# State space weights prepared behind the queries of both attentions; the first gating and a residual sum moved

## The diff under test

In the attentions, GpSimd waits for the queries (`q_ready`) before its helpers, in `a0g` too, and the residual sum of `a0l` moves behind that wait. The preparation of the state space weights is cut in two: `begin` (clipping, scaling, the constant row, the first half of B and a first part of C) as a tail of `a0g`, behind the splitting; `finish` (the rest, and the decay) in `a0l`. ScalarE's exponentials of the decay no longer wait. In the state space the residual sum goes from behind the first gating to the start of GpSimd's program, and the first gating from GpSimd to VectorE, between the last scan and the second gating.

```diff
--- before.py
+++ after.py
@@ -627,8 +627,11 @@
                 for t in range(NT):
                     pool.wait_ge(rms_var_ready, t + 1)
                     nc.gpsimd.tensor_tensor(rms[:, t:t + 1], var[:, t:t + 1], m.neg_half[:, 0:1], ALU.pow).then_inc(rms_ready, 1)
+            pool.wait_ge(q_ready, 1)
+            if local:
                 nc.gpsimd.tensor_tensor(base[:, :], m.X[:, :], m.H1[:, :], ALU.add).then_inc(base_ready, 1)
             gap.gpsimd(pool)
+            tail.gpsimd(pool)
             if local:
                 norm_power(nc, pool, m, xn)
     close_stage(m)
@@ -1138,46 +1141,42 @@
                 norm_power(nc, pool, m, xn)
     close_stage(m)
 
-def state_space_weights(nc, m):
+def state_space_weights(nc, m, part):
+
 
 
 
     I2, HALVES, S, GROUPS, BOUND = 96, 2, 8, 6, 5.0
     w = m.a1
-    clipped, exp_ready, row_ready = (signal(nc, m, "a1w_" + k) for k in ("clipped", "exp_ready", "row_ready"))
-
     both = (w.decay[:, 0, :], w.decay_rows)
     r = nothing(nc, m)
 
-    def scalar(act, *step):
-        act.wait_ge(clipped, 2)
-        for v in both:
-            last = nc.scalar.activation(v, v, ACT.Exp)
-        last.then_inc(exp_ready, 1)
-
-    def sync(sp):
-        sp.wait_ge(row_ready, 1)
-        sp.dma_start(w.drive_w[I2 + 1:I2 + 2, :, :].rearrange("p c f -> p (c f)"), w.decay_rows).then_inc(w.row_written, 16)
-
-    def gpsimd(pool):
-
+    def drive(c):
+        nc.gpsimd.tensor_tensor(w.drive_w[0:I2, c, :].rearrange("p (i s) -> p i s", s=S),
+                                m.ident[0:I2, 0:I2].unsqueeze(2).to_broadcast([I2, I2, S]),
+                                w.b[:, c * S:(c + 1) * S].unsqueeze(1).to_broadcast([I2, I2, S]), ALU.mult)
+
+    def read(c, sign):
+        nc.gpsimd.tensor_tensor(w.read_w[:, sign, c, :, :], w.pick.rearrange("p (g i) -> p g i", g=GROUPS),
+                                (w.c_t, w.c_neg)[sign][:, c * GROUPS:(c + 1) * GROUPS].unsqueeze(2).to_broadcast([P, GROUPS, I2]), ALU.mult)
+
+    def begin(pool):
+
+        pool.wait_ge(m.loaded["a1"], m.total["a1"])
+        for v, log in zip(both, (w.alog, w.decay_rows)):
+            nc.gpsimd.tensor_scalar(v, log, -5.0, 0.0, ALU.max, ALU.min)
+        nc.gpsimd.tensor_scalar(w.b, w.b, 0.1, None, ALU.mult)
+        nc.gpsimd.tensor_scalar(w.c_neg, w.c_t, -1.0, None, ALU.mult)
         nc.gpsimd.drain()
         nc.gpsimd.memset(w.drive_w[I2:I2 + 1, :, :], -BOUND)
         nc.gpsimd.drain()
-        pool.wait_ge(m.loaded["a1"], m.total["a1"])
-        for v, log in zip(both, (w.alog, w.decay_rows)):
-            nc.gpsimd.tensor_scalar(v, log, -5.0, 0.0, ALU.max, ALU.min).then_inc(clipped, 1)
-        nc.gpsimd.drain()
-        nc.gpsimd.tensor_scalar(w.b, w.b, 0.1, None, ALU.mult)
-        nc.gpsimd.tensor_scalar(w.c_neg, w.c_t, -1.0, None, ALU.mult)
-        nc.gpsimd.drain()
-        for c in range(HALVES):
-            nc.gpsimd.tensor_tensor(w.drive_w[0:I2, c, :].rearrange("p (i s) -> p i s", s=S),
-                                    m.ident[0:I2, 0:I2].unsqueeze(2).to_broadcast([I2, I2, S]),
-                                    w.b[:, c * S:(c + 1) * S].unsqueeze(1).to_broadcast([I2, I2, S]), ALU.mult)
-            for sign, c_t in enumerate((w.c_t, w.c_neg)):
-                nc.gpsimd.tensor_tensor(w.read_w[:, sign, c, :, :], w.pick.rearrange("p (g i) -> p g i", g=GROUPS),
-                                        c_t[:, c * GROUPS:(c + 1) * GROUPS].unsqueeze(2).to_broadcast([P, GROUPS, I2]), ALU.mult)
+        drive(0)
+        read(0, 0)
+
+    def finish(pool):
+        drive(1)
+        for c, sign in ((0, 1), (1, 0), (1, 1)):
+            read(c, sign)
         pool.wait_ge(exp_ready, 1)
         for v, result, factor in zip(both, (w.decay[:, 1, :], w.decay_rows), (-1.0, BOUND)):
             nc.gpsimd.drain()
@@ -1188,8 +1187,20 @@
             last = nc.gpsimd.tensor_scalar(result, v, factor, None, ALU.mult)
         last.then_inc(row_ready, 1)
         nc.gpsimd.drain()
-    r.sync = sync
-    r.scalar, r.gpsimd = scalar, gpsimd
+
+    def scalar(act, *step):
+        for v in both:
+            last = nc.scalar.activation(v, v, ACT.Exp)
+        last.then_inc(exp_ready, 1)
+
+    def sync(sp):
+        sp.wait_ge(row_ready, 1)
+        sp.dma_start(w.drive_w[I2 + 1:I2 + 2, :, :].rearrange("p c f -> p (c f)"), w.decay_rows).then_inc(w.row_written, 16)
+    if part == 0:
+        r.gpsimd = begin
+    else:
+        exp_ready, row_ready = signal(nc, m, "a1w_exp_ready"), signal(nc, m, "a1w_row_ready")
+        r.gpsimd, r.scalar, r.sync = finish, scalar, sync
     return r
 
 def state_space(nc, m, tag, kinds, spare, loads=None):
@@ -1356,8 +1367,12 @@
                 if k + 1 < CHUNKS:
                     linear(k + 1)
                 clamp(k)
+            dve.wait_ge(y_moved, 1)
+            dve.wait_ge(gate_ready, 1)
+            nc.vector.tensor_scalar(gated[:, 0, :], gated[:, 0, :], BOUND, -BOUND, ALU.min, ALU.max)
+            nc.vector.drain()
+            nc.vector.tensor_tensor(gated[:, 0, :], gated[:, 0, :], gate[:, 0, :], ALU.mult).then_inc(first_gated, 1)
             dve.wait_ge(y_ready, 2)
-            dve.wait_ge(gate_ready, 1)
             nc.vector.tensor_scalar(gated[:, 1, :], ps_y(1), shift[:, 1:2], BOUND, ALU.add, ALU.min)
             nc.vector.drain()
             nc.vector.scalar_tensor_tensor(out=gated[:, 1, :], in0=gated[:, 1, :], scalar=-BOUND, in1=gate[:, 1, :], op0=ALU.max,
@@ -1381,17 +1396,12 @@
         @block.gpsimd
         def _(pool):
             nc.gpsimd.memset(clamp_coef[:, :, :, 1].rearrange("p r t -> p r t"), -1.0).then_inc(ones_ready, 1)
+            nc.gpsimd.tensor_tensor(base[:, :].rearrange("p (t d) -> p t d", t=NT), m.X[:, :].rearrange("p (t d) -> p t d", t=NT),
+                                    w.out_b.unsqueeze(1).to_broadcast([P, NT, D]), ALU.add).then_inc(base_ready, 1)
             pool.wait_ge(gates_moved, 1)
             for c in range(HALVES):
                 nc.gpsimd.tensor_scalar(gate[:, c, :], gate[:, c, :], BOUND, -BOUND, ALU.min, ALU.max).then_inc(gates_clipped, 1)
 
-            pool.wait_ge(y_moved, 1)
-            pool.wait_ge(gate_ready, 1)
-            nc.gpsimd.tensor_scalar(gated[:, 0, :], gated[:, 0, :], BOUND, -BOUND, ALU.min, ALU.max)
-            nc.gpsimd.drain()
-            nc.gpsimd.tensor_tensor(gated[:, 0, :], gated[:, 0, :], gate[:, 0, :], ALU.mult).then_inc(first_gated, 1)
-            nc.gpsimd.tensor_tensor(base[:, :].rearrange("p (t d) -> p t d", t=NT), m.X[:, :].rearrange("p (t d) -> p t d", t=NT),
-                                    w.out_b.unsqueeze(1).to_broadcast([P, NT, D]), ALU.add).then_inc(base_ready, 1)
             norm_power(nc, pool, m, on)
             spare.gpsimd(pool)
             norm_power(nc, pool, m, xn)
@@ -2179,8 +2189,8 @@
         start(nc, m)
         ffn_ternary(nc, m, "f0a", [(PLAIN, m.XN), (THEN_RMS, m.Z)], fold_latent, first=True,
                     loads=issue("m1_raw", "a1", "m1"))
-        grouped_attention(nc, m, "a0g", False, None, split_gated, nothing)
-        grouped_attention(nc, m, "a0l", True, [(TWICE, m.Z)], state_space_weights, nothing)
+        grouped_attention(nc, m, "a0g", False, None, split_gated, lambda nc, m: state_space_weights(nc, m, 0))
+        grouped_attention(nc, m, "a0l", True, [(TWICE, m.Z)], lambda nc, m: state_space_weights(nc, m, 1), nothing)
         ffn_ternary(nc, m, "f0b", [(PLAIN, m.XN)], nothing, loads=issue("m2_raw", "a2"))
         early.close()
         relative_memory = ExitStack()
```

## The computation

```python
# L0 attention: a global attention, then a local one; both
q, k = qk_norm(rope(q)), qk_norm(rope(k))          # 16 query heads of 8, 4 key heads
y = softmax(where(mask, q @ k.T / sqrt(8), -1e30)) @ v    # causal; the local one: 32 tokens back
x = x + merge(y) @ wo

# L1 attention: a state space, 192 channels x 8 states
x_ssm, gate = split(clip(layer_norm(x) @ W_in.T, -5.0, 5.0))
decay = clip(-exp(clip(A_log, -5.0, 0.0)), -2.0, -0.01) * 0.9
def step(h, x_t):                                  # over the 256 tokens
    h = clip(h * decay + x_t[:, :, None] * B * 0.1, -5.0, 5.0)
    return h, clip(einsum('bid,id->bi', h, C), -5.0, 5.0)
out = clip(ys * tanh(gate) @ W_out.T, -5.0, 5.0)
x = x + layer_norm(out)
```

## Baseline

| | |
|---|---|
| median of 3 runs (lowest to highest) | 385.58 us (383.46 to 385.64) |
| the profiled execution: time, span of its slowest core | 386.74 us, 385.0 us |
| spans of the 8 cores | 378.1 to 385.0 us |
| busy: PE, PEld, DVE, ACT, POOL | 87%, 75%, 52%, 40%, 17% |

### Its profile

How to read it: one execution, slowest core, us unless ns; L and a number is a source line. 1 busy time by engine, 2 the same in 40 slices (tenths; PEclk the granted TensorE clock), 3 DMA queues, 4 the chain that set the end, 5 groups by cost and what they waited for, 6 DMA issues and landing times. The chain is left out here.

```text
span 385.0 us, 6551 instructions; the slowest of 8 cores (378.1 to 385.0 us)
## 1 busy us (share of the span) xinstructions
PE 335.0 (87%) x2418; PEld 288.6 (75%) x2418; DVE 199.4 (52%) x590; ACT 152.3 (40%) x312; POOL 66.7 (17%) x81
## 2 busy tenths in 40 slices
PE   2797977498979989889999998999789998899976
PEld 2696657457879877568998996888689986876663
DVE  1857129512566539966663230566662247466065
ACT  3123820262327246524315445554235434113633
POOL 0012908601118710220010010000010020200010
PEclk9999989596999989999999999999999999976899
DMA  6393000000770000007000001544200000000000
GB/s 142 104 275 120 2 2 0 2 3 0 269 302 5 0 2 0 0 2 298 32 2 1 3 0 48 162 141 140 60 1 2 3 0 1 2 0 2 0 2 14
DMA packets 9320, 20.61 MB, mean 54 GB/s; under 512 B 1060, under 2 KB 7368, under 8 KB 8648
## 3 DMA queue, kind: packets, MB, share of 16 engines
q1 hardware_dynamic: 9288, 20.19, 16.3%
HBM read 16.90 MB, written 3.28 MB: 52 GB/s over the span
## 5 line engine op out<-in xcount | busy, mean ns | idle before, releaser
L81 PE MATMUL psum<-w_columns 128*128 128x128 f32 x592 | 88.6, 304 | 0.3 <-PEq L385 0.3
L81 PEld LDWEIGHTS psum<-w_columns 128*128 128x128 f32 x592 | 81.7, 217 | 2.5 <-issue 1.5
L117 POOL TENSOR_TENSOR a_xn_inv<-a_xn_var,w_columns 128x1 f32<-128x1 f32 x6 | 3.4, 571 | 88.0 <-DVE a_xn_var L108 88.0
L995 ACT ACTIVATE m2b_hid<-psum,w_columns 128x256 f32<-128x256 f32 x32 | 12.4, 478 | 11.4 <-PE psum L39 11.4
L995 ACT ACTIVATE m2a_hid<-psum,w_columns 128x256 f32<-128x256 f32 x32 | 12.4, 478 | 11.4 <-PE psum L39 11.4
L954 PE MATMUL psum<-w_m_w,m2a_hid 128*128 128x128 f32 x128 | 15.8, 277 | 0.5 <-ACT m2a_hid L995 0.5
L954 PE MATMUL psum<-w_m_w,m2b_hid 128*128 128x128 f32 x128 | 15.8, 277 | 0.5 <-ACT m2b_hid L995 0.5
L954 PEld LDWEIGHTS psum<-w_m_w,m2b_hid 128*128 128x128 f32 x128 | 14.9, 192 | 0.9 <-ACT m2b_hid L995 0.7
L954 PEld LDWEIGHTS psum<-w_m_w,m2a_hid 128*128 128x128 f32 x128 | 14.9, 192 | 0.9 <-ACT m2a_hid L995 0.7
L1345 DVE TENSOR_TENSOR_SCAN a_clamped<-a_clamp_coef,a_bounds 128x512 f32<-128x512 f32 x12 | 15.3, 1281 | 0.0
L1891 ACT ACTIVATE a_p<-a_p,a_nmax 128x256 f32<-128x256 f32 x16 | 8.0, 500 | 17.6 <-DVE a_nmax L1920 17.6
(11 more groups left out here) (600 smaller groups left out, 825.5 us busy)
## 6 DMA issues: line engine op xcount, KB each, us to landing
a_scratch<-a_pos SPq DMA_DIRECT2D x8, 384.0 KB, 2.5
shared<-in_m_w SPq DMA_DIRECT2D x1, 2048.0 KB, 10.0
w_m_w<-in_m_w SPq DMA_DIRECT2D x1, 2048.0 KB
a_shifted<-a_scratch SPq DMA_DIRECT2D x8, 256.0 KB, 2.7
shared<-in_m_up SPq DMA_DIRECT2D x1, 1792.0 KB, 9.4
w_a_w<-in_a_w SPq DMA_DIRECT2D x1, 1536.0 KB, 13.3
w_a_w_rel<-in_a_w_rel SPq DMA_DIRECT2D x1, 1024.0 KB, 6.3
w_a_w<-in_m_pick SPq DMA_DIRECT2D x1, 896.0 KB, 11.7
```

Source lines behind the costliest of these rows:

```text
L81: nc.tensor.matmul(m.psum[:, bank, 0:P], m.ident, m.ones, start=True, stop=True)
L995: last = nc.scalar.activation(hid[:, e % 2, c * SEQ:(c + 1) * SEQ], ps_up(e)[:, c * SEQ:(c + 1) * SEQ], ACT.Gelu, bias=m.m2_b1[:, e * C + ...
```

## Timing with the edit

The edit saved 2.6% of the run time.

| | before | after |
|---|---|---|
| median | 385.64 us (5 runs) | 376.14 us (5 runs) |
| ratio, 95% interval | | 0.9738 [0.9684, 0.9792] |
| profiled execution: time, slowest core's span | 386.74 us, 385.0 us | 375.4 us, 373.6 us |
| spans of the 8 cores | 378.1 to 385.0 us | 366.3 to 373.6 us |
| DVE, POOL busy | 199.4, 66.7 us | 190.3, 63.8 us |

A forecast was written before the change was run, and what follows sets the result against it. VectorE was taken to set the pace where the change acts, held up by GpSimd in the local attention. Terms 9.15 + 0.9 + 1.2 = 11.3 us off 385.58 us gave 374.3 us, range 371.5 to 378.5 us.

The forecast's parts named there:

- the main mechanism: Local attention: VectorE and GpSimd get in each other's way at the buffer memory; weights behind the queries bring 9.15 us back.
- the clock at the end of the local attention: Local attention's end, at clock 0.57: with no hole before, it may stay up, worth 0 to 2.4 us, taken as 1.2.
- all 9.15 us: Local attention, tiny scaling to first score: 14.15 us against 5.00 us in the global attention; the whole difference should go.
- the half clock of TensorE: Local attention: TensorE's clock of 0.5 behind the idle stretch, counted within the 9.15 us, without a size of its own.
- The comparison with the global attention: Global attention, same instruction to first score: 5.00 us, where nothing of GpSimd overlaps yet; used as the mark.
- The state space stage: Last two clamping scans give back 0.92 us; the gating, about 0.8 us, fits VectorE's 0.88 us wait: net 0.9 us.
- The split over both attentions: Moved work finds room: global GpSimd, 8 us idle, gets about 6 us; local GpSimd is free until the closing norm.
- the way named for the other side: Both attentions: evictions and normalisations behind the queries stretch equally, GpSimd closes late, about 387 us; slower by over 1%: 0.02.

## Looking back

### Why the prediction was right, and by how much its terms were off

The prediction said 374.3 us, 11.3 us less than before; measured were 376.1 us, and 10.1 us less by the ratio 0.9738, whose interval is 8.0 to 12.2 us. The direction, the main mechanism and the places were right. The total is too coarse to tell which term was off; the stages on the traces tell it: the clock at the end of the local attention was half of what was put down, and the reason given for it did not hold.

- The main cause of the measured gain is that GpSimd no longer works beside VectorE while the queries and keys of the local attention are made. GpSimd makes weights for a later stage there, in a stream of six large products. The prediction put the stretch from a tiny scaling on VectorE to the first score at 14.15 us against 5.00 us in the global attention, and expected all 9.15 us back. After the change it takes 5.00 us on every core. The 9.15 us were those of the slowest core; the mean over eight cores fell from 13.90 to 5.00 us, by 8.90 us. With GpSimd's wait for the queries taken out of the changed kernel, 381.01 us were measured, and the local attention took 34.21 instead of 28.90 us: a cast of 0.22 us then took 3.76 us. Although about half of GpSimd's work stayed in another stage, only 4.58 of the 9.89 us were kept.
- The prediction counted the half clock of TensorE as a part of these 9.15 us, caused by the hole, that is TensorE's idle stretch of 7.21 us while VectorE is held. That is right: with the stall kept and TensorE fed with unused matmuls, the scaling still took 5.15 us, but the clock stayed at 1.00 on all eight cores and the stretch fell to 11.86 us. Hence 6.86 us of held operations and 2.04 us of clock. The whole kernel did not gain by it (ratio 1.0013), since a later stage lengthened by 2 us for a reason that stays open.
- The comparison with the global attention was read as free of GpSimd. It isn't quite: GpSimd's splitting starts there at 37.90 us, inside the stretch from 35.47 to 40.47 us. VectorE had two short operations of the stretch left by then, 0.42 us each; they take 0.42 us too where the splitting starts later, as after the change. So the 5.00 us were a fair mark.
- The step that was off is the term for the clock at the end of the local attention, "0 to 2.4 us; I take 1.2", with the reason that without the hole the clock may stay up. From the first score to the stage's end the mean fell by 0.36 + 0.29 = 0.65 us. The dip had been read from one core, the slowest, and three of the eight had none there before the change, although they had the hole: their last part took 3.53 us, as at the full clock after. After the change, without the hole, five cores still took 4.2 to 4.8 us there. So the dip does not hang on the hole alone. Nor is its size fixed: with only the state space stage put back, the same local attention gained 1.16 us at this place instead of 0.65 us.
- The state space stage was put at 0.9 us and gave 1.0 us: the last two scans went from 3.32 to 2.31 us once GpSimd's gating and residual sum no longer ran beside them, and the gating, 0.7 us on VectorE, fitted into a wait of 0.88 us. With only this stage put back, it took 1.0 us more at either level of the clock.
- Not priced was 0.34 us at the start of the local attention, where the residual sum on GpSimd had stretched the second half of the normalisation from 0.29 to 0.74 us, and its filling of a constant row a mask operation from 0.30 to 1.56 us. How the 0.34 us divide between the two is not shown.
- Not foreseen was 0.9 us at the end of the program: the transfer that writes the result lands after 1.8 us instead of 2.5 to 3.0 us. It goes with the change in the state space, since with only that stage put back it took 2.5 to 2.9 us again; the reason stays open.
- The split over both attentions, which the prediction took as harmless, is indeed so, and nearly superfluous: with all of the preparation behind the local queries except two clippings of 0.4 and 0.6 us, the kernel took 375.75 us. Without that exception it took 385.49 us in its one run: ScalarE's exponentials waited for the clipping ahead of its copies of the queries, which cost 2.3 us from scaling to score, and on six of eight cores TensorE's clock then fell to 0.50, which cost 5.6 to 7.2 us more.

The terms as measured, 8.90 + 0.34 + 0.65 + 1.0 + 0.9 = 11.8 us, are those of the mean core, whose span fell by 12.3 us in the two profiled executions (381.0 to 368.7 us). The time is that of the slowest core, and other stages of one kernel differ by several us from core to core (the last attention from 33.0 to 39.2 us), so the distance to the 10.1 us is not explained further.

That the contention would move along with the work, the way named for the other side, did not happen: behind the queries VectorE reads mostly the accumulation memory (PSUM), where TensorE puts its results. With the whole preparation behind the queries, VectorE's reciprocals (0.21 us) and products (0.23 us) lie beside GpSimd's large products and are as long as without them.

The Trainium skill, in "SBUF — State Buffer", section "Who interferes with whom", says that VectorE and GpSimd share one pair of ports. Copies, casts and scalings of VectorE need it in their fast modes, and operations with two inputs from the buffer memory (SBUF) need it against a GpSimd instruction that reads that memory. The rows agree: casts, scalings and rotations were held, and the reciprocals and products that read the accumulation memory were not (0.21 and 0.23 us). The same section of the Trainium skill says that whoever issues first gets the pair "for the whole instruction; the other **fully blocks**". The measurement goes beyond one instruction: the scaling was held through four products, and through one only (1.47 us) when a drain left some 0.15 us between them.

### What to carry to other kernels

When a tiny VectorE operation takes microseconds, look at what GpSimd runs beside it: a stream of its instructions without gaps held one small operation through four of six, and cutting the stream up mostly spread the loss over the operations that followed (8.46 us instead of 9.22 us). Put such work where VectorE reads the accumulation memory or waits; before moving it, list who waits for its small results, and leave those few operations ahead (here that decided between 375.75 and 385.49 us). Price such a term as the mean over the cores, at the same clock, since one core's stretch may hold a dip that others don't have.

### What the runs showed that I had not expected

- A blocked operation need not be let in at the end of one GpSimd instruction: 5.14 us behind four products that follow each other, 1.47 us with drains between them. It did get in at the end of the fourth, although the fifth followed without a gap; what ends the hold is open.
- With the wait for the queries alone added to the kernel before, TensorE waited 2.2 us for its first score on every core. On six of eight cores a clock of 0.50 followed; on the slowest it lasted from about 74 to past 91 us, although TensorE was busy for 5.00 of 5.00 us from 75 us on. The two other cores kept 1.00 behind the same wait. The part of the stage from the first score to the first residual sum took 18.5 to 20.1 us or 12.9 us accordingly. What decides between the two is not shown.
- GpSimd's residual sum beside the scans took 1.69 us, and 0.73 us alone, while the two scans took 3.32 instead of 2.31 us: both sides of the conflict pay. The scans have both inputs in the buffer memory, which fits; no run changed that.
